# Attention sums four value products at a time, in a new order on every engine, and the last gate products of the shared expert stand before its down products

### What is the reference?

```
# self attention, 16 query heads of 16, one key head and one value head, causal
qkv = x @ Wqkv.T + b;  q: 16 heads of 16;  k, v: 16 wide
scores = (q . k) / 4, masked above the diagonal;  attn = softmax(scores)
x = layernorm(x + (attn @ v) @ out_w.T + out_b)
# cross attention on ctx (128 x 64): 32 query heads of 8, 8 key/value heads of 8
scores = (q . k) / sqrt(8);  x = layernorm(x + softmax(scores) @ v)
# feed forward: a shared (base) expert for all tokens, and the best 2 of 8 experts for each
base = (silu(x @ gate) * (x @ up)) @ down                  # inner size 512
out  = sum over the 2 chosen experts of share_e * expert_e(x)
x = layernorm(x + out + base)
```

### What was edited?

**Sums.** `v_s` gets 32 columns, and all four products of self attention (two key units, two halves of the heads) go one after the other into four strips of 32 partitions of one bank. In cross attention one `c_sum` handles four products into four strips. Both `c_sum` of a sequence go into the same bank: the second adds to it, and its weight tiles are read 16 columns earlier, so its values land in rows 16 to 24 of each strip, where the first one's tile is zero. There is one bank of sums for each kind of attention, so one `s_read`, `c_read`, `s_out`, `c_out`, `s_den` and `c_den` a sequence. The uses of the `misc` banks fall from 16 to 14 a step.

**Orders.** All tables but SyncE's are written anew; SyncE's has the same rows. GpSimd's has other deltas, which put `c_keys` and `x_bias` of a sequence ahead of the `s_split` that they followed.

**The end.** `HT_RING` grows from 5 to 8. TensorE does all four chunks of group 3 ahead of `base_outer` of group 2. VectorE's `add_shares` starts earlier and is spread among the products and takes.

The diff, cut to its core (a line of "..." marks what is left out):

```diff
-HT_RING = 5
+HT_RING = 8
...
-PROB_USE = {"s_exp": ("s_summed", 2), "c_exp": ("c_summed", 4)}
-SUM_USE = {"s_sum": ("s_sum_read", 2), "c_sum": ("c_sum_read", 2)}
+PROB_USE = {"s_exp": ("s_summed", 1), "c_exp": ("c_summed", 2)}
+SUM_USE = {"s_sum": ("s_sum_read", 1), "c_sum": ("c_sum_read", 1)}
...
-        v_s = two("v_s", [P, 64])
+        v_s = two("v_s", [P, 32])
...
-        v_c = two("v_c", [P, 2, 128])
+        v_c = two("v_c", [P, 2 * 144])
...
+        def value_places(v):
+
+            return v[:].rearrange("p (a c) -> p a c", a=2)[:, :, 0:128].rearrange("p a (j s) -> p a j s", j=4)
...
-            def s_sum(seq, b):
+            def s_sum(seq, unit):
...
-                wait(pe, sem["s_exp"], seq, 2, b + 1)
+                wait(pe, sem["s_exp"], seq, 2)
                 wait(pe, sem["s_rows_hi"], seq)
...
                 for h in range(2):
-                    mm = pe.matmul(sums[64 * h:64 * h + 64, n, :], v_s[p][:], prob[:, m, 512 * h:512 * h + 512], start=True, stop=True)
+                    for b in range(2):
+                        at = 64 * h + 32 * b
+                        mm = pe.matmul(sums[at:at + 32, n, :], v_s[p][:], prob[:, prob_ring.slot("s_exp", b, seq), 512 * h:512 * h + 512],
+                                       start=True, stop=True)
...
-            def c_sum(seq, unit):
+            def c_sum(seq, a):
...
-                for v in range(2):
-                    j = 2 * (unit % 2) + v
-                    mm = pe.matmul(sums[32 * j:32 * j + 32, n, :], v_c[p][:, a, 32 * j:32 * j + 32], prob[:, m, 512 * v:512 * v + 512],
-                                   start=True, stop=True)
+                for j in range(4):
+                    m, v = prob_ring.slot("c_exp", 2 * a + j // 2, seq), j % 2
+                    mm = pe.matmul(sums[32 * j:32 * j + 32, n, :], v_c[p][:, P * a + 32 * j:P * a + 32 * j + 32],
+                                   prob[:, m, 512 * v:512 * v + 512], start=(a == 0), stop=(a == 1))
...
-            for m in range(CHUNKS):
+            for m in range(CHUNKS - 1):
                 multiply(u + m)
             first = FIRST_OUTS + SORTED
-            later = [[0, 1], [2, 3], [4, 5], [6, 7]]
-            for m in range(TILES):
+            next_up = u + CHUNKS - 1
+            multiply(next_up)
+            add_shares(0)
+            multiply(next_up + 1)
+            for t in (1, 2):
+                add_shares(t)
+            multiply(next_up + 2)
+            for t in (3, 4):
+                add_shares(t)
+            multiply(next_up + 3)
+            add_shares(5)
+            for m in range(2 * TILES):
                 take(first + m)
...
+                if m == 2 * TILES - 2:
+                    variance(0)
+                    newton(0)
+                if m < 2 * TILES - 1:
+                    add_shares(6 + m)
...
-            base_chunk(GROUPS_FIRST + 1, 0)
+            for c in range(CHUNKS):
+                base_chunk(GROUPS_FIRST + 1, c)
             base_outer(GROUPS_FIRST)
-            for c in range(1, CHUNKS):
-                base_chunk(GROUPS_FIRST + 1, c)
             base_outer(GROUPS_FIRST + 1)
```

More of the change, by code:

```diff
@@ L54 @@
 PE_ORDER = [
-    ("s_proj", 0, 1), ("c_max", 2, 0), ("s_main", 0, 2), ("s_turn", 0, 3), ("c_max", 3, 0), ("s_res", 0, 1),
-    ("c_sum", 1, -1), ("s_main", 1, 2), ("c_shift", 0, 0), ("c_sum", 2, -1), ("s_max", 0, 3), ("c_sum", 3, -1),
-    ("c_main", 0, 0), ("c_out", 0, -1), ("s_sum", 0, 2), ("c_main", 1, 0), ("c_out", 1, -1), ("s_max", 1, 3),
-    ("c_turn", 0, 1), ("c_main", 2, 0), ("s_out", 0, 2), ("c_max", 0, 1), ("s_qkv", 0, 4), ("s_sum", 1, 2),
-    ("s_shift", 0, 3), ("c_main", 3, 0), ("s_out", 1, 2), ("c_max", 1, 1), ("c_sum", 0, 0),
@@ L60 @@
-    ("x2_logit", 0, -3), ("x2_turn", 0, -2),
+    ("s_proj", 0, 1), ("c_max", 2, 0), ("s_main", 0, 2), ("s_turn", 0, 3), ("c_max", 3, 0), ("s_res", 0, 1), ("s_main", 1, 2),
+    ("c_shift", 0, 0), ("s_max", 0, 3), ("c_sum", 1, -1), ("c_main", 0, 0), ("c_out", 0, -1), ("c_main", 1, 0), ("s_sum", 0, 2),
+    ("s_max", 1, 3), ("c_turn", 0, 1), ("c_main", 2, 0), ("s_qkv", 0, 4), ("s_shift", 0, 3), ("c_max", 0, 1), ("x2_logit", 0, -3),
+    ("c_sum", 0, 0), ("c_main", 3, 0), ("s_out", 0, 2), ("x2_turn", 0, -2), ("c_max", 1, 1),
@@ L68 @@
+    ("c_rsqrt", 0, -2), ("s_split", 0, 4), ("s_exp", 1, 2), ("s_log", 0, 1), ("s_rsqrt", 0, 1), ("c_keys", 0, 2),
+    ("c_read", 0, -1), ("c_exp", 0, 0), ("c_rows", 0, 1), ("c_exp", 1, 0), ("c_turn", 0, 1), ("c_exp", 2, 0), ("w_high", 0, 2),
+    ("s_read", 0, 2), ("x2_logit", 0, -3), ("w_high", 1, 2), ("s_rows", 0, 4), ("c_exp", 3, 0),
 ]
 DVE_ORDER = [
[L70 to L71 removed]
@@ L76 @@
-    ("s_shift", 0, 3),
+    ("w_low", 2, 0), ("s_den", 0, 1), ("s_out", 0, 1), ("c_max", 1, 0), ("s_rows", 0, 3), ("s_proj", 0, 1), ("c_max", 2, 0),
+    ("c_stats", 0, -2), ("c_keys", 0, 1), ("s_turn", 0, 3), ("c_aggr", 0, -2), ("c_max", 3, 0), ("s_res", 0, 1),
+    ("c_newton", 0, -2), ("s_stats", 0, 1), ("c_newton", 1, -2), ("s_aggr", 0, 1), ("c_shift", 0, 0), ("s_newton", 0, 1),
+    ("s_max", 0, 3), ("s_newton", 1, 1), ("c_newton", 2, -2), ("s_newton", 2, 1), ("s_ln", 0, 1), ("w_low", 0, 1),
@@ L77 @@
+    ("c_den", 0, -1), ("c_ln", 0, -2), ("c_rows", 0, 1), ("c_out", 0, -1), ("s_max", 1, 3), ("c_res", 0, -1), ("w_low", 1, 1),
+    ("s_bias", 0, 4), ("s_shift", 0, 3), ("c_max", 0, 1),
 ]
 POOL_ORDER = [
-    ("s_split", 0, 4), ("c_keys", 0, 1), ("x_bias", 0, 2), ("base_split", 0, 2),
+    ("base_split", 0, -3), ("c_keys", 0, -2), ("x_bias", 0, -1), ("s_split", 0, 1),
 ]
 SP_ORDER = [
-    ("load_xT", 0, 4), ("load_ctx", 0, 2), ("load_base", 0, 2), ("load_x", 0, 2),
-    ("store_w", 0, 0), ("load_w", 0, 3), ("store_x2", 0, -2),
+    ("load_xT", 0, 4), ("load_ctx", 0, 2), ("load_base", 0, 2), ("load_x", 0, 2), ("store_w", 0, 0), ("load_w", 0, 3),
```

146 lines of the change are left out of this document (63 added, 83 removed).

### Where does the old version spend its time?

The page is one execution under the profiler, slowest core; times in us unless marked ns, Lnnn a source line. Parts: engine busy times, 40 slices in busy tenths (PEclk is TensorE's granted clock), DMA queues, the critical chain, the costliest instruction groups (busy, mean ns, idle before and its releaser), DMA issues. The chain is left out here.

```text
span 701.9 us, 11383 instructions
## 1 busy us (share of the span) xinstructions
PE 627.2 (89%) x3351; PEld 425.6 (61%) x3379; DVE 458.5 (65%) x1020; ACT 333.9 (48%) x705; POOL 142.7 (20%) x159
## 2 busy tenths in 40 slices
PE   2767999999999999999887798999999999999981
PEld 2444455555455555555433576888888788887770
DVE  3479889888988888988764583344343344344296
ACT  2355777777777777776744311132322232223114
POOL 2033110111110111110100002143433343341000
PEclk9889999999999999999968799999999999999996
DMA  8104443324443234443320681016436653110703
GB/s 263 36 1 158 157 158 128 105 102 163 166 166 131 82 119 165 165 159 121 135 98 14 230 331 31 16 53 214 170 120 223 224 165 108 47 52 19 239 1 120
DMA packets 54440, 90.47 MB, mean 129 GB/s; under 512 B 6284, under 2 KB 25231, under 8 KB 54384
## 3 DMA queue, kind: packets, MB, share of 16 engines
q1 hardware_dynamic: 50640, 80.43, 33.2%
q0 software_dynamic: 3744, 9.31, 4.2%
HBM read 56.18 MB, written 34.47 MB: 129 GB/s over the span
## 5 line engine op out<-in xcount | busy, mean ns | idle before, releaser
L1169 ACT ACTIVATE silu<-inner 128x512 f32<-128x512 f32 x55 | 32.9, 598 | 159.7 <-PE inner L1550 110.6
L486 ACT ACTIVATE prob<-scores 128x1024 f32<-128x1024 f32 x96 | 98.4, 1027 | 13.0 <-PE scores L859 8.6
L1329 DVE TENSOR_TENSOR hT<-hiddenT,hT 128x512 fp32r<-128x512 f32 x39 | 27.0, 692 | 87.9 <-ACT hT L1175 87.9
L632 DVE TENSOR_REDUCE max_c<-scores 128x8 f32<-128x1024 f32 x64 | 78.0, 1218 | 8.8 <-PE scores L922 7.2
L1545 PE MATMUL inner<-weights,sT_hi 128*128 x156 | 68.7, 440 | 0.3
L946 PE MATMUL sums<-prob,v_c 128*32 128x512 f32 x256 | 66.9, 648 | 0.0
L1135 POOL DMA_INDIRECT chosen_y<-lane_hot,to_row x39 | 40.0, 1026 | 132.2 <-DVE lane_hot L1344 132.2
L1546 PE MATMUL inner<-weights,sT_hi 128*128 x156 | 61.5, 394 | 0.0
L398 POOL TENSOR_TENSOR xT_lo<-xT_in,xT_hi 128x256 fp32r<-128x256 f32 x16 | 11.9, 745 | 236.1 <-ACT xT_hi L457 236.1
L1129 POOL DMA_INDIRECT rows<-x,from_row x39 | 38.2, 979 | 87.8 <-DVE from_row L1311 76.2
L932 PE MATMUL scores<-q_c,k_c 128*128 128x512 f32 x128 | 46.5, 445 | 5.9 <-ACT prob L486 2.8
(11 more groups left out here) (218 smaller groups left out, 1430.0 us busy)
## 6 DMA issues: line engine op xcount, KB each, us to landing
split_w<-halves SPq DMA_DIRECT2D x32, 768.0 KB, 5.3
weights<-split_w SPq DMA_DIRECT2D x8, 3072.0 KB, 12.8
raw_w<-in_expert_w SPq DMA_DIRECT2D x16, 768.0 KB, 4.6
weights<-chosen_y SPq DMA_DIRECT2D x8, 512.0 KB, 7.5
xT_in<-in_xT SPq DMA_DIRECT2D x16, 128.0 KB, 4.6
x_in<-in_x SPq DMA_DIRECT2D x16, 128.0 KB, 3.6
x<-stream SPq DMA_DIRECT2D x16, 128.0 KB, 4.6
ctxT_in<-in_ctxT SPq DMA_DIRECT2D x16, 96.0 KB, 4.0
```

Source lines behind the costliest of these rows:

```text
L486: act.activation(prob[:, m, :], scores[:, n, :], ACT.Exp, scale=scale).then_inc(sem[exped], 1)
L632: dve.tensor_reduce(out_[:, 8 * unit:8 * unit + 8], scores[:, n, :].rearrange("p (h k) -> p h k", k=S), AX.X, ALU.max).then_inc(sem[read], 1)
```

### How long did it take before?

| | us |
|---|---|
| median of 3 runs | 705.23 |
| lowest, highest | 704.88, 706.71 |
| the profiled execution | 704.1 |
| its span, first to last instruction | 701.9 |
| TensorE busy | 627.2 (89%) |
| VectorE busy | 458.5 (65%) |
| ScalarE busy | 333.9 (48%) |
| GpSimd busy | 142.7 (20%) |

### Did it help?

The edit saved 5.9% of the run time.

The changed kernel takes 662.88 us (median of 4 runs, 662.35 to 665.03) against 705.06 us (703.38 to 706.71) for the kernel before in the same session. The ratio is 0.9408, with a 95% interval of 0.9377 to 0.9438. The forecast was 672.2 us with a range of 662.0 to 687.0. The direction was right. The gain is 42 us where the sum said 33, so the time lies only 0.9 us above the lower end of the range.

The account below looks back on a forecast made before the run. TensorE bounds mid-attention, VectorE's queue the last 30 us. Savings of 18.0 + 4.8 (steps), 4.0 (drain), 0.5 (fill) and 5.7 (end) make 33.0 us: 704.1 to 671.1, plus 1.1 for the median, 672.2 us; range 662 to 687.

Parts of the forecast that it names:

- The value products: TensorE in attention: four products at once cost 0.98 us a group, saving 1.96 in cross and 1.01 in self attention.
- The accident at 381.97 us: Place in the earlier trace where four passes start together and two units take about 0.9 us; basis for the 0.98 charged.
- The rival that a bank takes only two: Value products into one bank: groups need 1.96 us, TensorE's step about 20.4, total 690 us; chance 0.1.
- the Trainium skill's rule: Weight loads in line add 0.87 us a group, step 19.8 to 20.1, some 685 us; chance within another rival's 0.1.
- TensorE's step: Middle of attention: falls by 4.0, from 21.2 to 17.2 us (16.7 busy), leaving 2 us spare.
- VectorE's step: Middle of attention: VectorE binds next, 18.3 us of work plus 0.9 of waits, 19.2 us a step.
- three named places: VectorE's expected waits in the new attention step: 0.3 us before s_bias, 0.1 at s_den, 0.25 at c_max 1.
- The order: Moved entries in attention: small waits only; later SyncE loads and store cost nothing, up to 1 us a step if cover fails.
- The clock: Granted clock in attention steps: 1.00 expected with TensorE at 16.7 of 19.2 us (87%).
- The end: Last stretch: first share near 660.1 us, last variance at 690.0; 4.4 + 1.3 = 5.7 us gained.
- The uneven step of 20.2: Rival for attention: VectorE waits 1.9 us rather than 0.9, step 20.2, total 686 us; chance 0.2.
- The slower case: Rival for attention: products wait for readers of the misc banks, step 22.2, 9 us more, 714 us; chance 0.03.

Follow-up runs that it names:

- e4: Changed kernel with three more groups of four value products a step for TensorE, same result; 700.77 us, ratio 0.995.
- e3: Kernel before with the new sums alone, in the old order of all tables and with the old end; 687.24 us, ratio 0.9748.
- e1: Changed kernel with the end put back as it was in the kernel before; 669.13 us, ratio 0.9497.
- e9: Changed kernel with one of the three w_low subtractions left out on every engine; 657.58 us, ratio 0.9365.
- e11: Changed kernel with one w_low subtraction moved to GpSimd and the mask products of s_max left out; 660.77 us, ratio 0.9379.

### Why was the prediction right, and where it was not?

**The value products: right.** The group of four was charged 0.98 us and takes 1.00 to 1.04. From the start of each group to the start of the next, over one step of each trace (198.2 to 219.4 before, 182.8 to 201.3 after), the cross products fall from 3.92 to 2.03 us, by 1.89 (forecast 1.96), those of self attention from 2.02 to 1.04, by 0.98 (1.01). The accident at 381.97 us was a sound witness: now too four passes start together, in one bank. The rival that a bank takes only two falls.

With it falls, for this case, the Trainium skill's rule in "TensorE: Matmul & The Clock Gate", part 3, "What overlaps and what doesn't", that weight loads overlap running products only when their row group differs. By it a group would have cost 0.98 + 0.87, some 1.85 us, an estimate as in the prediction; the eight loads at 193.96 us take 0.16 us together.

**TensorE's step: mis-sized.** The text subtracted 4.0 from 21.2 and called 17.2 us TensorE's step (16.7 busy), with "2 us spare" in a step of 19.2. Busy time fell only from 20.66 to 17.20. The term that was too large is the transposes: 1.06 for two sets at 0.53 each. From start to start the four sets take 1.80 us before (0.41, 0.53, 0.47 and 0.39) and the two sets 1.16 after (0.43 and 0.73, of which 0.07 idle), so they give 0.64. Nor does the text count the gaps that TensorE keeps when it bounds in the new order, 1.15 us in e4 where they were 0.54 before. With them its step is 18.35, by the estimate above. In a step of 19.2 there would have been 0.85 to spare, and in the 18.5 of the result there is 0.15.

**VectorE's step, the term that made the miss.** The forecast was 18.3 busy and 0.9 waiting, 19.2; measured are 17.94 and 0.56, 18.5, the lowest step of the forecast's own range. Its two parts:

- Work. The reciprocals cost 0.33 us less (0.93 before, 0.60 after; forecast 0.32; the 128x32 one takes 0.35, the value taken). Another 0.35 went where no work was removed: a VectorE instruction that follows another without a wait mostly starts some 0.08 us before that one ends. Above, 184.57 + 1.22 is 185.79, and the next starts at 185.71. The row of 0.42 us behind a wait of 0.60 stands without a wait in the changed kernel (188.57), and adds 0.33, since the next starts at 188.90. Waits that vanish thus also shorten busy time, and a sum of durations from a waiting timeline is too long.
- Waits. Of the three named places, `s_bias` (0.3) and `s_den` (0.1) show none; `c_max` 1 (0.25) neither. One of 0.25 us before `s_max` 1 was not named. It is the only wait with a releaser in the step; the other 0.31 are pauses of 0.01 to 0.04 us between rows. The range of 0.2 to 2.6 us that the text gave for this sum held it; the value taken was near the low end and still too high. Nine steps forecast at 19.2 and three at 18.85 are 229.4 us, and 222.9 were measured: the 6.5 us by which that line of the table is off. In the drain it is 2.1 us, by steps of 14.9 and 17.0 where the text put 17 for the first and 18.1 for the second; the 29.2 us behind them are 1.2 more than it put.

**The order: taken for granted.** The forecast costed the order only as waits that do not come. It named loads and a store that SyncE issues some 3 us later at no cost, which holds: the first of them stands 3.6 us behind `s_bias` instead of 1.1, and in the steps of the changed kernel only GpSimd waits for a DMA, 1.4 us in all. It did not name the store of the split weights, which comes 3.2 us later with them, and did not see that the old place of `w_high` 0 had no slack left for it in a shorter step (e3: 2.4 us in the step shown), so that this move was worth 8.5 us by the ratios, 5.7 of them in the eleven steps of the traces. "Cost nothing" was right for the kernel as changed, and hid what the entry does.

**The clock: right in the full steps, not looked at in the fill.** 1.00 in full steps. In the interval ahead of the fifth `s_bias` it was 0.68 and TensorE needed 18.60 us of 21.0, where it was 0.99 before and the interval took 20.0. The fill gained all the same, 2.1 us where the text put 0.5, because the interval ahead of that one fell from 19.5 to 17.0 us. In the trace of e1, with the same attention, the gain is 2.9.

**The end: right.** First share against the last sorted tile's output: 19.55 us behind it before, 12.17 after, 7.4 gained (forecast 7.3). From there to the last variance 30.45 us (29.9), which is 3.5 more than the 26.9 before. Behind it 7.5 and now 6.2 us: the forecast's 1.3. Together 5.2 in the profiled pair, 6.1 and 6.3 in the experiments (5.7). Of the 30.45 us one wait was not in the sum, 0.71 us at 639.91 for the second down product of group 2. In e4, e9 and e11 VectorE waits there 1.17 to 1.57 and for the next one 0.76 to 1.16, and their end is 1.6 us longer. The shares were there in time, but not by the working: 651.62 + 7.5 is 659.1 and not 658, and in the changed kernel the loads are issued from 618.46 us on and take 8.4 in the median, which is 626.86, while the first share starts at 626.57 without a wait. The first pair must have landed sooner than the median of the eight.

**What was luck.** The sum was 9.3 us off and the range held the result by 0.9. That TensorE's step was put 1.15 us too short did no harm only because VectorE's is still the longer one, by 0.15 by the estimate above.

**The rivals.** The uneven step of 20.2 is what e3 shows in its worst steps, by a wait for a store and not for a `misc` bank. The slower case did not come: in the step shown no wait of TensorE for a reader exceeds the 0.45 us that was there before, and in the steps from 71.2 to 294.1 us none exceeds 0.7.

### What carries over to other kernels?

When the engine that bounds gets shorter work under a hand-written order, look for every wait that is zero only because the step is long: measure the distance from each DMA's issue to its user, and move those whose slack is smaller than what the step will lose. Sum a saturated VectorE step, and TensorE's groups, by start-to-start times, not by durations, and give TensorE the gaps that it keeps when it bounds. Work may go to GpSimd if it ends before VectorE reaches an instruction with two SBUF inputs and pushes nothing else of GpSimd's onto one. Once two engines are within some tenths of a us of the step, relieving one gives little. And before a difference in time is put down to an order, see in the traces in which stretch it lies and what clock was granted there.
